# Key parts written straight across the partition halves, and a quarter of the mask conversions on GpSimd

### Which function is being tuned?

```python
scores = einsum('bhnd,bhjcd->bhnjc', q, kc) / sqrt(Dh)
scores = clip(scores, -10.0, 10.0)
scores = where(mask == 0, -10.0, scores)      # mask: adj, by chunks
attn = softmax(scores, axis=-1)
ctx = einsum('bhnjc,bhjcd->bhnd', attn, vc)
out = layernorm(ctx @ Wo.T + bo + x) * gamma + beta
x = layernorm(x + out)
```

### What does the change do?

The keys of a slot are written by head: each engine takes one instruction for each half of the PSUM bank's partitions and writes straight into `k_parts`, the high part to partitions 0 to 63 and the low part to 64 to 127. `k_split`, the transfers and their semaphores are gone; the key bias is laid out per head, doubled over the halves. GpSimd now converts pieces 0, 4, 8, ... of the adjacency for the clip mask, and VectorE the other three of four; the loads and the turn to final bytes wait for the engine that had the piece. The conversion tests for "equal to zero" instead of "not equal", with another word for the turn.

```diff
+        def by_pool(n):
+            return n % MASK_PIECES == 0
+        def zero_found(n):
+            pooled = n // MASK_PIECES + 1
+            return (zero_by_pool, pooled) if by_pool(n) else (zero_ready, n + 1 - pooled)
...
-                    sp.wait_ge(nonzero_ready, n - A_RING + 1)
+                    sp.wait_ge(*zero_found(n - A_RING))
...
-            def place(st, m):
-                cols = slice(st * STEP, (st + 1) * STEP)
-                pool.wait_ge(low_ready, MATS * st + m + 1)
-                for side in range(2):
-                    source = k_split[m][side * DH:(side + 1) * DH]
-                    for part in range(2):
-                        pool.dma_start(l0.k_parts[part * DH:(part + 1) * DH, 2 * m + side, cols], source[:, part, :]
-                                       ).then_inc(parts_placed[m], DMA)
+            def find_zero(n):
+                g, r = pieces[n]
+                pool.wait_ge(adj_loaded[n % A_RING], DMA * (n // A_RING + 1))
+                nc.gpsimd.tensor_scalar(l0.clip_mask[:, r * PIECE:(r + 1) * PIECE, g * QG:(g + 1) * QG],
+                                        adj_in[n % A_RING][:], 0.0, NO_EDGE_BITS, ALU.is_equal, ALU.mult
+                                        ).then_inc(zero_by_pool, 1)
...
-            for st in range(STEPS):
-                if st == 1:
+            for n in range(NT // 2):
+                find_zero(MASK_PIECES * n)
+                if n % 2:
+                    keep_whole(n)
+                split_values(n)
+                if n == 1:
                     split_bo()
-                for m in range(PAIRS):
-                    place(st, m)
-                for n in range(TT // 2 * st, TT // 2 * (st + 1)):
-                    if n % 2:
-                        keep_whole(n)
-                    split_values(n)
...
+            def take_high(st, m):
...
+                for side in range(2):
+                    h, rows = 2 * m + side, half(side)
+                    last = nc.scalar.activation(keys(st, h)[0], bank[rows], ACT.Identity, bias=bias(wk_in, rows, h))
+                last.then_inc(high_ready, 1)
...
-                    if st >= 1 and m < PAIRS:
-                        act.wait_ge(parts_placed[m], st * 4 * DMA)
+                    take_high(st, m)
...
-                dve.wait_ge(nonzero_ready, n + 1)
-                nc.vector.tensor_scalar(words, words, MINUS_CLIP_WORD, None, ALU.bitwise_xor).then_inc(mask_ready, 1)
+                dve.wait_ge(*zero_found(n))
+                dve.wait_ge(*zero_found(n + 1 - MASK_PIECES))
+                nc.vector.tensor_scalar(words, words, CLIP_WORD, None, ALU.bitwise_xor).then_inc(mask_ready, 1)
...
+                for side in range(2):
+                    h = 2 * m + side
+                    high, low = keys(st, h)
+                    last = nc.vector.scalar_tensor_tensor(out=low, in0=bank[half(side)], scalar=bias(wk_in, half(0), h),
+                                                          in1=high, op0=ALU.add, op1=ALU.subtract)
+                last.then_inc(low_ready, 1)
...
-                        find_nonzero(n)
+                        if not by_pool(n):
+                            find_zero(n)
```

More of the change, by code:

```diff
@@ L39 @@
 ONE_IN_F8 = 56.0
-EDGE_BITS = -32.0
-MINUS_CLIP_WORD = 0xB0B0B0B0 - (1 << 32)
+NO_EDGE_BITS = -32.0
+CLIP_WORD = 0x50505050
 EDGE_WORD = 0x38383838
@@ L166, in project_layer0 @@
         wqT = sb("wqT", [P, FC, H, 2, DH], F32)
-        wk_in = sb("wk_in", [P, FC * F + PAIRS], F32)
+        wk_in = sb("wk_in", [P, FC * F + H], F32)
         wvT = sb("wvT", [P, FC, F], F32)
@@ L174, in project_layer0 @@
         x_in = [sb(f"xT_in{i}", [P, FC, STEP], F32) for i in range(2)]
-        k_split = [sb(f"k_split{m}", [P, 2, STEP], F16) for m in range(PAIRS)]
         v_sum = [sb(f"v_sum{i}", [P, 2, H, DH], F32) for i in range(2)]
@@ L196, in project_layer0 @@
         low_ready = sem("low_ready")
-        parts_placed = [sem(f"parts_placed{m}") for m in range(PAIRS)]
         v_ready = sem("v_ready")
@@ L206, in project_layer0 @@
         no_edge_ready = sem("no_edge_ready")
-        nonzero_ready = sem("nonzero_ready")
+        zero_ready = sem("zero_ready")
+        zero_by_pool = sem("zero_by_pool")
         mask_ready = sem("mask_ready")
@@ L216, in weights, with bias, half, keys @@
             return wqT[:, fc, h].rearrange("p s d -> p (s d)")
[L218 to L225, removed]
+        def bias(packed, rows, h):
+            return packed[rows, FC * F + h:FC * F + h + 1]
+        def half(side):
+            return slice(side * DH, (side + 1) * DH)
+        def keys(st, h):
+            at = l0.k_parts[:, h, st * STEP:(st + 1) * STEP]
+            return at[half(0)], at[half(1)]
         pieces = [(g, r) for g in range(GROUPS) for r in range(PIECES)]
@@ L332, in split_bo @@
                     pool.wait_ge(bo_step, 7 + i)
-            for st in range(STEPS):
-                if st == 1:
-                    split_bo()
-                for m in range(PAIRS):
-                    place(st, m)
-                for n in range(TT // 2 * st, TT // 2 * (st + 1)):
-                    if n % 2:
-                        keep_whole(n)
-                    split_values(n)
+            for n in range(NT // 2):
[4 more added lines that the diff above has]
+                if n == 1:
+                    split_bo()
             pool.wait_ge(bo_step, 9)
             pool.wait_ge(v_whole, TT // 2 * STEPS // 2)
-            for m in range(PAIRS):
-                pool.wait_ge(parts_placed[m], STEPS * 4 * DMA)
         @block.tensor
@@ L413, in sign_edges @@
                                      ACT.Sign, bias=0.5, scale=-1.0).then_inc(signed, 1)
+            def take_high(st, m):
+                slot = MATS * st + m
+                bank = qk_ps[slot % QK_BANKS]
+                if m >= PAIRS:
+                    h = m - PAIRS
+                    nc.scalar.activation(l0.q_parts[:, st, h, 0], bank[:], ACT.Identity, bias=bias(wq_in, slice(0, P), h)
+                                         ).then_inc(high_ready, 1)
+                    return
+                for side in range(2):
+                    h, rows = 2 * m + side, half(side)
+                    last = nc.scalar.activation(keys(st, h)[0], bank[rows], ACT.Identity, bias=bias(wk_in, rows, h))
+                last.then_inc(high_ready, 1)
             act.wait_ge(constants_ready, 1)
@@ L422, in _ @@
                     act.wait_ge(qk_ready, MATS * st + m + 1)
-                    if st >= 1 and m < PAIRS:
-                        act.wait_ge(parts_placed[m], st * 4 * DMA)
+                    take_high(st, m)
                     slot = MATS * st + m
-                    nc.scalar.activation(parts(st, m)[0], qk_ps[slot % QK_BANKS][:], ACT.Identity, bias=bias(m)
-                                         ).then_inc(high_ready, 1)
                     for n in range(first_piece[slot], first_piece[slot + 1]):
@@ L438, in _, with find_zero @@
         def _(dve):
-            def find_nonzero(n):
+            def find_zero(n):
                 g, r = pieces[n]
@@ L442, in find_nonzero @@
                 nc.vector.tensor_scalar(l0.clip_mask[:, r * PIECE:(r + 1) * PIECE, g * QG:(g + 1) * QG],
-                                        adj_in[n % A_RING][:], 0.0, EDGE_BITS, ALU.not_equal, ALU.mult
-                                        ).then_inc(nonzero_ready, 1)
+                                        adj_in[n % A_RING][:], 0.0, NO_EDGE_BITS, ALU.is_equal, ALU.mult
+                                        ).then_inc(zero_ready, 1)
             def turn_to_edges(n):
@@ L465, in take_low @@
                 dve.wait_ge(high_ready, slot + 1)
-                high, low = parts(st, m)
-                nc.vector.scalar_tensor_tensor(out=low, in0=qk_ps[slot % QK_BANKS][:], scalar=bias(m), in1=high,
-                                               op0=ALU.add, op1=ALU.subtract).then_inc(low_ready, 1)
+                bank = qk_ps[slot % QK_BANKS]
+                if m >= PAIRS:
+                    h = m - PAIRS
+                    high, low = l0.q_parts[:, st, h, 0], l0.q_parts[:, st, h, 1]
+                    nc.vector.scalar_tensor_tensor(out=low, in0=bank[:], scalar=bias(wq_in, slice(0, P), h), in1=high,
+                                                   op0=ALU.add, op1=ALU.subtract).then_inc(low_ready, 1)
+                    return
+                for side in range(2):
[4 more added lines that the diff above has]
+                last.then_inc(low_ready, 1)
             def add_bias(n):
@@ L1601 @@
         bias = np.asarray(inputs[_WEIGHTS["b" + short[1]]])
-        columns = bias.reshape(PAIRS, P).T if short == "Wk" else np.tile(bias.reshape(H, DH).T, (2, 1))
+        columns = np.tile(bias.reshape(H, DH).T, (2, 1))
         shared[f"in_{short}"] = np.ascontiguousarray(np.concatenate([rows, columns], axis=1))
```

### Where does the old version spend its time?

The page is one execution under the profiler, slowest core; times in us unless marked ns, Lnnn a source line. Parts: engine busy times, 40 slices in busy tenths (PEclk is TensorE's granted clock), DMA queues, the critical chain, the costliest instruction groups (busy, mean ns, idle before and its releaser), DMA issues. The chain is left out here.

```text
span 518.4 us, 18824 instructions; the slowest of 8 cores (510.2 to 518.4 us)
## 1 busy us (share of the span) xinstructions
PE 472.9 (91%) x8145; PEld 370.8 (72%) x8145; DVE 446.8 (86%) x829; ACT 425.2 (82%) x792; POOL 282.8 (55%) x240
## 2 busy tenths in 40 slices
PE   4998997999999999999999979897788999999990
PEld 1554542777777777777777768666788999999990
DVE  0668997999999999999999957983999899999995
ACT  2575994999999999999999962474999999967935
POOL 1559664999999999999999944740000000000011
PEclk9998997999999999999999989999789899999996
DMA  6999970000000000001700000000202002000004
GB/s 164 313 326 321 338 241 1 1 3 4 1 3 2 3 3 1 3 3 32 201 2 3 3 2 1 0 3 0 86 4 83 4 4 87 4 4 5 4 4 162
DMA packets 13635, 31.46 MB, mean 61 GB/s; under 512 B 2480, under 2 KB 7792, under 8 KB 13168
## 3 DMA queue, kind: packets, MB, share of 16 engines
q1 hardware_dynamic: 12528, 28.15, 17.2%
q0 software_dynamic: 1024, 2.10, 1.3%
HBM read 26.02 MB, written 2.13 MB: 54 GB/s over the span
## 5 line engine op out<-in xcount | busy, mean ns | idle before, releaser
L694 POOL TENSOR_TENSOR attend_rest<-attend_probs 128x1024 f16<-128x1024 f32 (+1 forms) x128 | 210.9, 1680 | 12.6 <-ACT attend_probs L618 12.5
L643 DVE SCALAR_TENSOR_TENSOR attend_probs<-attend_s_ps,layer_clip_mask 128x1024 f32<-128x1024 f32 x128 | 156.5, 1224 | 13.8 <-PE attend_s_ps L577 13.8
L618 ACT ACTIVATE attend_probs<-attend_probs 128x1024 f32<-128x1024 f32 x128 | 144.1, 1126 | 10.9 <-DVE attend_probs L643 10.8
L577 PE MATMUL attend_s_ps<-staging_memory,layer_k_parts 128*128 128x512 f16 x512 | 133.3, 385 | 4.5 <-PEq L163 3.8
L627 ACT ACTIVATE attend_o_ps<-attend_o_ps,attend_inverse 128x64 f32<-128x64 f32 x448 | 106.2, 351 | 0.2 <-DVE attend_inverse L650 0.2
L602 PE MATMUL attend_o_ps<-layer_v_split,attend_probs 128*128 128x64 f16 x896 | 95.4, 195 | 0.0
L601 PE MATMUL attend_o_ps<-layer_v_split,attend_probs 128*128 128x65 f16 x896 | 95.1, 192 | 0.0
L604 PE MATMUL attend_o_ps<-layer_v_split,attend_rest 128*128 128x65 f16 x896 | 94.8, 191 | 0.0
L601 PEld LDWEIGHTS attend_o_ps<-layer_v_split,attend_probs 128*128 128x128 bf16 x896 | 87.3, 101 | 7.2
L602 PEld LDWEIGHTS attend_o_ps<-layer_v_split,attend_probs 128*128 128x128 bf16 x896 | 83.2, 97 | 7.2
L604 PEld LDWEIGHTS attend_o_ps<-layer_v_split,attend_rest 128*128 128x128 f16 x896 | 83.5, 99 | 0.0
(11 more groups left out here) (139 smaller groups left out, 869.7 us busy)
## 6 DMA issues: line engine op xcount, KB each, us to landing
project_adj_in<-adjT SPq DMA_DIRECT2D x32, 512.0 KB, 8.0
project_xT_in<-xT SPq DMA_DIRECT2D x4, 512.0 KB, 8.0
layer_k_parts<-project_k_split POOLq DMA_DIRECT2D x32, 64.0 KB, 6.0
staging_memory<-in_x SPq DMA_DIRECT2D x4, 512.0 KB, 9.7
attend_src_row<-src_rows SPq DMA_DIRECT2D x2, 1024.0 KB, 4.9
out<-staging_memory SPq DMA_DIRECT2D x4, 512.0 KB, 3.0
layer_src_row<-src_rows SPq DMA_DIRECT2D x1, 1024.0 KB, 7.0
project_wq_in<-in_Wq SPq DMA_DIRECT2D x1, 258.0 KB, 12.3
```

Source lines behind the costliest of these rows:

```text
L577: mm = nc.tensor.matmul(s_ps[u % S_RING][:, kt, :], l0.k_parts[:, h, keys], l0.q_parts[:, g, h, part], start=part == 0, stop=part == 1)
L618: nc.scalar.activation(probs[u % P_RING][:], probs[u % P_RING][:], ACT.Exp, bias=EXP_BIAS, scale=SCALE).then_inc(probs_ready, 1)
L643: nc.vector.scalar_tensor_tensor(out=probs[u % P_RING][:], in0=s_ps[u % S_RING][:], scalar=-RAW_CLIP, in1=l0.clip_mask[:, KT * j:KT * (j + ...
L694: nc.gpsimd.tensor_tensor(rest[u % P_RING][:, :, start:], words[:, :, start:], halves[:, :, 2 * start + 1::2], ALU.subtract).then_inc(rest ...
```

### What were the times without the change?

| what | value |
|---|---|
| time, median | 520.48 us |
| profiled execution | 520.16 us; span of its slowest core 518.4 us |
| busy share of the span | PE 91%, DVE 86%, ACT 82%, POOL 55% |
| granted TensorE clock, mean of that core | 0.965 |
| DMA share, 10 to 70 us / 70 to 80 us | 0.97 to 1.03 / 0.43 |
| software DMA queue (key parts) | 2.10 MB, 1.3% of 16 engines' span |
| first matmul of attention | 80.76 us |
| POOL, subtraction of 128x1024 (L694), mean | 1,680 ns |
| POOL, cast of 128x256 to bfloat16 (L322) | 0.93 us |

### What was predicted before the run?

VectorE was taken to end the projection stage and so set the change in time; -1.6 -0.2 +3.4 +1.5 gave about +3 us, part of the wait perhaps absorbed, so 522 us, range 515 to 528 us.

### Faster or slower?

The kernel now needs 3.2% more time.

The changed kernel takes 1.032 times as long as the one before (95% interval 1.030 to 1.035), about 16.7 us more: 536.3 and 537.3 us against 519.4, 520.2 and 520.5 us.

What follows compares the result with a forecast made beforehand.

Steps and rivals of the forecast that it cites:

- a single wait: Projection stage: VectorE, turning pieces 8 to 11 at 39.85 us, waits about 3.4 us for GpSimd's piece 8, ready at 43.3 us.
- the length of a conversion: GpSimd in the projection stage: each conversion to bytes takes 1.68 us, as for its 128x1024 subtraction.
- The way to slower: GpSimd conversions at its casts' rate, 3.7 us, each of eight delaying next values and loads some 2 us: 536 us; chance 0.06.
- The stage before attention: The change acts only in the projection stage, before about 81 us; the time moves by what that stage's end moves.
- The price of the keys: VectorE's own work stays level: eight conversions of 768 ns leave, eight more key subtractions of 746 ns come.
- the 2.1 MB of transfers that are gone: Projection stage: 32 key transfers fall away, with VectorE's 1.62 us wait at 51.81 us and some 1.7 us of DMA a step.
- Contention: VectorE in the projection stage: GpSimd's eight more conversions, half of them colliding, slow it by 1.5 us or more.

### Why was the prediction wrong?

- **Main cause.** The change loses about 16.7 us (ratio 1.032) because GpSimd's conversions close a loop with the loads of the projection stage: a load waits until GpSimd has converted the piece in its buffer, this conversion stands behind a value split on GpSimd (its subtraction for the layer's values), the split waits for ScalarE's copy of the values, and the copy stands behind a piece that is loaded later. In each step (eight pieces) two conversions lie on this loop one after the other. With the two conversions of a step moved ahead of the splits, and nothing else changed, one of them lies on it, and the kernel took 523.1 us instead of 536.8 us (the mean of the changed kernel's 536.3 and 537.3). With one adjacency buffer more it took 526.8 us.
- **The step that failed: a single wait.** The forecast was 522 us, 515 to 528 us. It saw that the piece converted behind the split of the output bias (piece 8) would be late, and counted 3.4 us for VectorE's wait there, once. It did not follow the late conversion to the loads, and from there back to GpSimd's next split; so it held one wait where the trace of the changed kernel has them in each step. VectorE waited only 2.16 us at that place, but 13.6 us at six of the eight turns of four pieces to their final bytes; SyncE's queue waited 52.5 us for GpSimd, and the DMA share from 30 to 40 us fell from 0.98 to 0.42.
- **A term of the wrong size: the length of a conversion.** It was taken as 1.68 us, called that of a subtraction of the same shape. That figure is a mean over two shapes of this subtraction; over 128x1024 alone it takes 1.89 us (the line stands below). The conversion takes 3.86 us. In the loop the length is paid about five times over: with half of each conversion given back to VectorE it took 2.14 us, and the kernel 527.4 us. An estimate by that slope: 1.68 us would have given about 526 us (8.1 us of loss, less 0.46 times 5.0), which is still within the forecast range. Length and order were both needed to leave it: 3.9 us in the other order gives 523.1 us.
- **The way to slower that was given too little.** The forecast named it: 3.7 us for each conversion, from the rate of GpSimd's casts (0.93 us for 256 columns), which delays the next values and loads each time, 536 us. The length and what is delayed came out so, with a conversion of 3.86 us, but slower by over 2% had a chance of 0.06. That its time fits as well as it does is partly luck. It added 2 us for each of eight conversions; at the slope above, the 2.18 us more for a conversion are worth about 11 us, an estimate, and the order alone, at an unchanged length, is worth 13 us.
- **What held.** The stage before attention is the only place of the loss. The price of the keys is as forecast: a subtraction over half the partitions took 748 ns, over all 746 ns, so that two of them per slot cost what eight conversions give back.
- **What the new key writes are worth.** Without the conversions on GpSimd, and with VectorE doing all 32, the kernel took 517.9 us, ratio 0.998 (0.997 to 1.000): as a whole they come out level. This does not make the 2.1 MB of transfers that are gone worth nothing. VectorE has 6.0 us more of key subtractions in that kernel than in the kernel before (12.0 against 6.0), and against it stand 1.9 us less in its mask groups (conversions and turns: 35.6 against 37.5) and 3.8 us less of waiting ahead of conversions, keys and queries (19.8 against 23.6). How much of this the transfers caused was not separated.
- **Contention, forecast as 1.5 us or more, is larger.** In the better order VectorE has eight conversions fewer, and yet its three mask groups take longer than in the kernel that converts all on VectorE: 37.5 us (21.6, 8.6 and 7.3) against 35.6 us (23.7, 6.3 and 5.6). At the lengths of that kernel the same work would be 30.1 us, an estimate (24 times 758 ns, 6.3 and 5.6), so some 7 us are added; in the changed kernel it is some 6 us (20.2, 6.8 and 9.1). So even in the better order handing over a quarter of the conversions takes no load off VectorE. Of the 5 us by which that order is slower than no conversions on GpSimd at all, VectorE's rows show 1.9 us in these groups and 2.2 us of waiting at one turn; the rest was not separated.

GpSimd's subtraction in the kernel before, by shape, 0 to 100 us:

```profile
L694 POOL TENSOR_TENSOR attend_rest<-attend_probs 128x1024 f16<-128x1024 f32 x5 | 9.5, 1892 | 7.4 <-ACT attend_probs L618 7.3
...
L694 POOL TENSOR_TENSOR attend_rest<-attend_probs 128x768 f16<-128x768 f32 x4 | 5.9, 1466 | 0.0
```

VectorE's groups in that better order, 0 to 105 us (conversions, then the turns of the mask and of the edges):

```profile
L458 DVE TENSOR_SCALAR layer_clip_mask<-project_adj_in 128x1024 int8<-128x1024 int32 x24 | 21.6, 910 | 17.8 <-DMA project_adj_in<-adjT 17.6
...
L477 DVE TENSOR_SCALAR layer_clip_mask<-layer_clip_mask 128x1024 int32<-128x1024 int32 x8 | 8.6, 1080 | 2.4 <-POOL layer_clip_mask L285 2.2
L468 DVE TENSOR_SCALAR const_edge_bytes<-const_edge_bytes 128x1024 int32<-128x1024 int32 x8 | 7.3, 918 | 0.0
```

### What carries over to other kernels?

Before work is handed to an engine with free time, write down its instructions in order and ask of each what it waits for and who waits for it: if a buffer's release stands behind something that needs a later load, each us of the new work is paid once per turn of that loop. Take the length of the new instruction, by its own shape and not from a mean over several, from the slowest row of the same engine that could be like it, and see what the sum would be by it. And work that leaves the engine that ends a stage must be counted with what the new place takes back from that engine.

### What did the runs show of the hardware?

A GpSimd conversion from int32 to int8 with two operations took 3.86 us for 128x1024, or 3.8 ns a column, against 0.68 to 0.69 us for the undisturbed one on VectorE: 5.6 times as long. The Trainium skill, in "GPSIMD Engine Reference", section 4.1 (Engine selection), has one-input elementwise work on GpSimd at roughly line rate; by that page's 1.2 GHz an estimate would be 0.85 us for 1024 columns, and the trace disagrees, so the measurement decides.

Beside GpSimd's work some of VectorE's conversions and turns grow longer, and others do not. In the changed kernel eight of VectorE's conversions ran wholly beside one of GpSimd's: four took 1.32 to 1.53 us and four 0.68 to 0.69 us. The four longest turns of the edge bytes, 1.60 to 1.61 us instead of 0.69 us, began beside a value split of GpSimd. What grows longer is not held up to the end of GpSimd's instruction. Timelines of VectorE and of GpSimd in the changed kernel:

```profile
74.02 1.47 DVE L456 TENSOR_SCALAR layer_clip_mask<-project_adj_in 128x1024 int8<-128x1024 int32 x1
```

```profile
77.47 0.61 POOL L299 COPY layer_v_whole<-project_v_sum 128x512 f32<-128x512 f32 x1
```

GpSimd's conversion ran from 73.90 us until about 77.5 us, where the copy shown here begins; VectorE's, of the same kind, began inside it at 74.02 us and was done by 75.5 us, in 1.47 us instead of 0.69 us. The Trainium skill, in "SBUF — State Buffer", section "Who interferes with whom", has a VectorE instruction in a two-port mode contend with GpSimd for a shared pair of ports: whichever of the two issues first has the pair for its whole instruction, while the other is fully blocked. That the two engines can disturb each other agrees with the trace; that the second stands until the first is done does not show here, as VectorE ended some 2 us ahead of GpSimd.
